# VectorE merges GpSimd's sums, gathers in six slots, and the block-diagonal x0 placed by DMA

## The chip, the cores and the metric

The kernel runs on one core of a Trainium2 chip. The metric is the time of one execution on the device in microseconds; of several runs the median counts. The engines are named as in the profile: PE is TensorE, DVE is VectorE, ACT is ScalarE, POOL is GpSimd, and SP is the queue from which most DMAs are issued. Gathers are issued from POOL.

## The reference

512 samples have 39 fields each. Every field picks one row of 16 numbers from its own table. On these 39 x 16 values a compressed interaction network of three layers runs, and a small dense network follows. All values are fp32.

```python
e = stack([tbl_f[ids[:, f]] for f in range(39)], axis=1)      # (512, 39, 16)
x0 = xk = e
for W in (f0, f1, f2):                                        # (39*39, 128), (128*39, 128), (128*39, 128)
    z = einsum('bfd,bgd->bfgd', x0, xk).reshape(b, f * g, d)
    xk = einsum('bpd,pm->bmd', z, W)
    outs.append(xk)
z = sum(concatenate(outs, axis=1), axis=-1)                   # (512, 384)
h = concatenate([z, dense_ctx], axis=1)
h = maximum(h @ W_top1 + b_top1, 0); h = maximum(h @ W_top2 + b_top2, 0)
y = h @ W_top3
```

## The kernel before

**Tiles and steps.** A tile is 8 samples with their 16 values each: 128 pairs (sample, value). Three tiles make a step, 64 tiles make 22 steps, the last with one tile. Each engine has its instruction stream written out by hand: two steps outside a loop, a hardware loop over pairs of steps, and two steps behind it (`run_steps`). Every engine waits on semaphores where it needs another's result, and works strictly in the order in which its stream is written. Buffers come in twos, by the parity of the step (`par`) or of the tile (`tp`).

**Getting x0.** POOL gathers a step's rows with 8 indirect DMAs (L349), two steps ahead; `take_rows` (L337) copies the indices first. SP's `spread` (L284) waits for a step's gathers, writes them to a scratch in DRAM (L294), waits for that, waits until the products of the step before are made (`pairs_ready`, L299), and loads two layouts: `x0_rep` (L303) and the 1.2 MB `x0_shifted` (L312). PE transposes the gathered rows (L675), and ACT copies them to `x0_rows` (L425), which has one row per pair (sample, value) and a column per field, and a column of ones.

**Layer 1, one step ahead.** DVE multiplies `x0_rep` by `x0_shifted` in 7 pieces (L539), PE sums them with the weights `w0` (L686), ACT rounds the result to `x1_hi` (L433), DVE makes the rest `x1_lo` (L546) and the sum r0 (L552). These steps stand among the chunks of the step before, at the places `AT_MULTIPLY` and `AT_SUM` (ten chunks to a tile, counted over the three tiles).

**Layer 2, per tile.** The 39 fields are ten chunks of four (the last of three). For each chunk PE makes y = x1 times the weights of four fields, 512 columns wide, as three matmuls of split numbers (L698 to L700), in one of five PSUM banks. Each 128 columns are then to be multiplied by the field's column of `x0_rows`, and all are to be added up. `KIND` says who does that: chunks 2, 5 and 8 DVE multiplies and adds into `acc_v` in one instruction per field, out of PSUM (L576). The other seven ACT multiplies (L460): chunk 0 straight into `acc_v`, chunk 1 straight into `acc_g`, and five into `prod`. Of these, chunks 3, 6 and 9 DVE adds to `acc_v`, in two halves each (L585), and chunks 4 and 7 POOL adds to `acc_g` (L370). At the tile's end `acc_g` is folded from four lanes of 128 to one on POOL (L377, L380). DVE folds `acc_v` once at the tile's end (L591) and once more in the next tile after chunk 2 (`fold_again`, L597); after chunk 3 `make_x2` (L605) adds both sums to x2.

**Layer 3.** It is wanted only summed over the 16 values, so S = sum over the values of x0 times x2 will do. PE makes it by one product of x2 with `x0_diag` (L708), after chunk 8 of the next tile; `x0_diag` has x0 of the tile's 8 samples side by side, each in its own 16 partitions and zeros elsewhere, 8 x 40 columns. POOL makes it by multiplying with a mask (L359), at the start of each tile's work. ACT copies S out (L439). Behind the loop PE multiplies S by the third weights, and the dense network follows.

**POOL's stream in a step**: `take_rows` for the step two ahead; then for each tile the x0_diag product, the add of chunk 4, the add of chunk 7, and two folds. `GATHERS_AT` puts the gathers before these adds: three and one in the first tile, three and one in the second, none in the third.

## Time and profile before

| | |
|---|---|
| runs shown | 736.7, 737.4 and 743.51 us, median 737.4 us |
| the profiled execution's own time | 730.63 us |
| its span in the profile | 728.3 us |
| mean granted clock of PE | 0.991 |

The profile is that of one execution, on the one core; its own time is a little below those of the runs. Times in a trace count from the start of the span. In a table of waits and in idle times, the engine behind the arrow is the one whose work came last by the trace. Matmuls are pipelined: two that follow without a wait start closer together than one lasts.

### The profile page before, as it was taken

What the parts mean: (1) busy time and instruction counts of PE and PEld (TensorE: products, weight loads), DVE (VectorE), ACT (ScalarE), POOL (GpSimd) and SP (SyncE); (2) the same over time, 40 slices, a digit from 0 to 9 for tenths busy, and PEclk for the clock granted to TensorE, in tenths of its full rate; (3) what the DMA queues carried; (4) which work ended last, traced back from release to release, by engine and by line L of the source; (5) the groups of instructions that cost most, each with busy time, mean ns of one, the idle gap of its engine ahead of it and who ended that gap; (6) DMA issues with size and microseconds to landing.
All of it is one profiled execution on the core that took longest, in us unless ns stands there. A gap on an engine that the chain in (4) does not pass through costs nothing.

```text
span 728.3 us, 13595 instructions
## 1 busy us (share of the span) xinstructions
PE 654.8 (90%) x2599; PEld 479.2 (66%) x2599; DVE 652.8 (90%) x1591; ACT 548.2 (75%) x1895; POOL 546.2 (75%) x536
## 2 busy tenths in 40 slices
PE   0879989998989998998998998999799999999998
PEld 0657766766766765776676676677577667776663
DVE  3278999999999899899999989989989998899792
ACT  3069777886977977888797797787688778698781
POOL 6656987887698798688788879869868886765530
PEclk9999999999999999999999999999999999999999
DMA  5342021120211202202012020220211202101200
GB/s 198 111 141 86 5 86 48 43 87 6 82 23 66 85 3 86 86 3 86 23 65 83 6 85 7 81 85 3 86 53 35 86 8 81 57 30 56 86 0 1
DMA packets 18455, 42.66 MB, mean 59 GB/s; under 512 B 5581, under 2 KB 14454, under 8 KB 15851
## 3 DMA queue, kind: packets, MB, share of 16 engines
q1 hardware_dynamic: 12804, 41.10, 16.3%
q0 software_dynamic: 5632, 1.35, 2.0%
q8 instruction: 7, 0.11, 0.1%
q14 instruction: 12, 0.10, 0.0%
HBM read 40.42 MB, written 2.00 MB: 58 GB/s over the span
## 4 chain that ended last, share of the span: by engine, by line
PE 40%; POOL 17%; issue 15%; DVE 13%; DMA 9%; ACT 4%; SPq 1%; DVEq 1%; POOLq 0%; ACTq 0%
PE y_ps L698 9%; PE y_ps L699 9%; PE y_ps L700 9%; POOL gathered L349 8%; PE x_ps L686 6%; DMA x_shifted<-x_scratch 6%; POOL acc_g L370 6%; DVE acc_v L576 4%; ACT prod L460 3%; DVE acc_v L585 3%; DVE s_lo L651 3%; PE s_ps L708 2%; DMA gathered<-in_table,rows_now 2%; POOL acc_g L377 2%; DVE pairs L539 1%
## 5 line engine op out<-in xcount | busy, mean ns | idle before, releaser
L460 ACT ACTIVATE prod<-y_ps,x_rows 128x128 f32<-128x128 f32 x1216 | 338.6, 385 | 72.6 <-PE y_ps L700 58.9
L698 PE MATMUL y_ps<-w_hi,x_hi 128*128 128x512 f32 (+1 forms) x640 | 312.3, 488 | 25.5 <-DVE acc_v L576 20.1
L699 PE MATMUL y_ps<-w_lo,x_hi 128*128 128x512 f32 (+1 forms) x640 | 251.2, 392 | 0.0
L700 PE MATMUL y_ps<-w_hi,x_lo 128*128 128x512 f32 (+1 forms) x640 | 250.5, 391 | 0.0
L349 POOL DMA_INDIRECT gathered<-in_table,rows_now x176 | 213.9, 1215 | 46.6 <-issue 43.9
L585 DVE TENSOR_TENSOR acc_v<-acc_v,prod 128x256 f32<-128x256 f32 (+1 forms) x384 | 219.8, 611 | 23.0 <-ACT prod L460 21.9
L370 POOL TENSOR_TENSOR acc_g<-acc_g,prod 128x512 f32<-128x512 f32 x128 | 174.7, 1365 | 81.3 <-ACT prod L460 78.8
L576 DVE SCALAR_TENSOR_TENSOR acc_v<-y_ps,x_rows,acc_v 128x128 f32<-128x128 f32 x768 | 214.1, 337 | 2.1 <-PE y_ps L700 2.1
L698 PEld LDWEIGHTS y_ps<-w_hi,x_hi 128*128 128x128 f32 x640 | 121.4, 190 | 85.6 <-DVE acc_v L576 43.1
L699 PEld LDWEIGHTS y_ps<-w_lo,x_hi 128*128 128x128 f32 x640 | 122.1, 191 | 38.9 <-issue 0.7
L700 PEld LDWEIGHTS y_ps<-w_hi,x_lo 128*128 128x128 f32 x640 | 121.5, 190 | 26.0
L686 PE MATMUL x_ps<-pairs,w 117*128 117x384 f32 (+1 forms) x308 | 122.1, 480 | 5.8 <-DVE pairs L539 5.8
L539 DVE TENSOR_TENSOR pairs<-x_rep,x_shifted 117x384 f32<-117x384 f32 (+1 forms) x154 | 105.8, 689 | 17.1 <-DMA x_shifted<-x_scratch 16.8
L460 ACT ACTIVATE acc_v<-y_ps,x_rows 128x128 f32<-128x128 f32 x256 | 73.2, 376 | 14.9 <-PE y_ps L700 14.1
L460 ACT ACTIVATE acc_g<-y_ps,x_rows 128x128 f32<-128x128 f32 x256 | 74.1, 393 | 2.3 <-PE y_ps L700 1.7
L686 PEld LDWEIGHTS x_ps<-pairs,w 117*128 117x128 f32 x308 | 58.0, 191 | 20.1 <-issue 5.8
L708 PE MATMUL s_ps<-x_diag,x 128*128 128x320 f32 x128 | 47.9, 456 | 18.5 <-DVE x L605 18.5
L439 ACT ACTIVATE S<-s_ps 128x320 f32 (+1 forms) x64 | 28.7, 448 | 39.8 <-PE s_ps L708 37.5
L359 POOL TENSOR_TENSOR x_diag<-x_rows,mask_sb 128x320 f32<-128x320 f32 x64 | 55.5, 867 | 0.2
L377 POOL TENSOR_TENSOR acc_g<-acc_g 128x256 f32<-128x256 f32 x64 | 51.6, 806 | 5.0
L591 DVE TENSOR_TENSOR acc_v<-acc_v 128x256 f32<-128x256 f32 x64 | 51.6, 807 | 1.5
L708 PEld LDWEIGHTS s_ps<-x_diag,x 128*128 128x128 f32 x128 | 23.0, 191 | 30.8 <-DVE x L605 15.2
(68 smaller groups left out, 352.1 us busy)
## 6 DMA issues: line engine op xcount, KB each, us to landing
x_shifted<-x_scratch SPq DMA_DIRECT2D x21, 1228.5 KB
x_rep<-x_scratch SPq DMA_DIRECT2D x22, 175.5 KB
gathered<-in_table,rows_now POOLq DMA_INDIRECT x176
S<-in_w SPq DMA_DIRECT2D x3, 832.0 KB, 9.1
w_raw<-in_w SPq DMA_DIRECT2D x1, 1344.0 KB, 8.6
x_scratch<-gathered SPq DMA_DIRECT2D x22, 58.5 KB
wt_sb<-in_wt SPq DMA_DIRECT2D x1, 768.0 KB, 8.2
w_raw<-in_w SPq DMA_DIRECT2D x1, 768.0 KB, 4.9
```

Of the source, the lines that this page charges most:

```text
L349: nc.gpsimd.indirect_dma_start(out=gathered[:, par, r * DIM:(r + 1) * DIM], out_offset=None, in_=table, in_offset=bass.IndirectOffsetOnAxi ...
L370: nc.gpsimd.tensor_tensor(acc_g[:, tp, 0:width], acc_g[:, tp, 0:width], prod[:, SLOT[c], 0:width], ALU.add).then_inc(g_op, 1)
L377: nc.gpsimd.tensor_tensor(acc_g[:, tp, 0:2 * CROSS], acc_g[:, tp, 0:2 * CROSS], acc_g[:, tp, 2 * CROSS:4 * CROSS], ALU.add).then_inc(g_op, 1)
L460: last = nc.scalar.activation(into[:, i * CROSS:(i + 1) * CROSS], y_bank(c)[:, i * CROSS:(i + 1) * CROSS], ACT.Copy, scale=x0_rows[:, par, ...
L539: nc.vector.tensor_tensor(pairs[0:rows, buf, 0:width], x0_rep[0:rows, 0:width], x0_shifted[0:rows, begin:begin + width], ALU.mult).then_in ...
L576: nc.vector.scalar_tensor_tensor(lane, y_bank(c)[:, i * CROSS:(i + 1) * CROSS], x0_rows[:, par, t, f:f + 1], lane, ALU.mult, ALU.add).then ...
L585: nc.vector.tensor_tensor(acc_v[:, tp, lanes], acc_v[:, tp, lanes], prod[:, SLOT[c], lanes], ALU.add).then_inc(v_op, 1)
L686: mm(out, w0[0:rows, w], pairs[0:rows, buf, 0:width], start=first, stop=final).then_inc(pairs_used, 1)
L698: mm(y, hi, w1_hi[:, w], start=True, stop=False)
L699: mm(y, hi, w1_lo[:, w], start=False, stop=False)
L700: mm(y, lo, w1_hi[:, w], start=False, stop=True).then_inc(y_for_vector if KIND[c] == MULT_V else y_for_scalar, 1)
L708: mm(s_ps[:, 0:SPT * FCOLS], x2[:, tp, :], x0_diag[:, tp, :], start=True, stop=True).then_inc(s_made, 1)
```

## The change

Four edits to the program:

- DVE adds chunks 3, 6 and 9 whole, not in halves (`V_STEPS` 1 for 2). At the end of each tile a new `merge` adds the whole 512 columns of `acc_g` to `acc_v`, once POOL's adds (`g_op`) are done. `fold` moves to the place of `fold_again`, and `make_x2` takes the last two lanes of `acc_v`. POOL's folds are gone.
- `x0_diag` becomes a buffer for two whole steps, cleared once by DVE at the start. SP places each step's x0 in it with 8 copies from `x0_rows`, one per sample of a tile, 16 partitions each (`diag` in SP's stream). ACT, before it overwrites `x0_rows`, and PE, before it makes S, wait for these copies (`diag_loaded`). POOL's product and the mask are gone.
- The gathers stand before all six adds of a step: numbers 4 to 7 of the step two ahead, then numbers 0 to 3 of the step three ahead. Numbers 0 to 3 of step 2 are issued before the loop, and POOL's stream has four steps behind the loop for two.
- SP's stream is ordered anew: `diag(s - 1)` stands before `spread(s)`.

```diff
 PRODUCTS_TO = [sum(k != MULT_V for k in KIND[:c + 1]) for c in range(Y_CHUNKS)]
-V_STEPS = [chunk_fields(c) if KIND[c] == MULT_V else 2 if KIND[c] == ADD_V else 0
+V_STEPS = [chunk_fields(c) if KIND[c] == MULT_V else 1 if KIND[c] == ADD_V else 0
            for c in range(Y_CHUNKS)]
 V_OPS_TO = [sum(V_STEPS[:c + 1]) for c in range(Y_CHUNKS)]
 V_OPS = V_OPS_TO[-1]
 G_OPS_TO = [sum(k == ADD_G for k in KIND[:c + 1]) for c in range(Y_CHUNKS)]
-G_OPS = G_OPS_TO[-1] + 1
+G_OPS = G_OPS_TO[-1]
 
...
 PAIR_BUFS = 3
-GATHERS_AT = [(0, 1, 2), (3,), (4, 5, 6), (7,), (), ()]
+GATHERS_BEGUN = 4
+GATHERS_AT = [(4, 5), (6,), (7,), (0,), (1, 2), (3,)]
 AT_FOLD, AT_X2 = 2, 3
 AT_S = 8
 
 
...
 
-        def run_steps(engine, step):
+        def run_steps(engine, step, last_pairs=1):
 
             step(0, 0, 0)
             step(1, 1, 0)
-            with engine.Fori(1, STEPS // 2 - 1) as k:
+            with engine.Fori(1, STEPS // 2 - last_pairs) as k:
                 step(k * 2, 0, k)
                 step(k * 2 + 1, 1, k)
-            step(STEPS - 2, 0, STEPS // 2 - 1)
-            step(STEPS - 1, 1, STEPS // 2 - 1)
+            for s in range(STEPS - 2 * last_pairs, STEPS):
+                step(s, s % 2, s // 2)
 
...
 
+            def diag(s, par, pair):
+
+                sp.wait_ge(rows_copied, s + 1)
+                sp.sem_inc(sp_waits_over, 1)
+
+                wait(sp, s_made, (s - 1) * GROUPS)
+                sp.sem_inc(sp_waits_over, 1)
+                for b in range(SPT):
+                    rows = slice(b * DIM, (b + 1) * DIM)
+                    sp.dma_start(x0_diag[rows, par, :, b * FCOLS:(b + 1) * FCOLS],
+                                 x0_rows[rows, par, :, :]).then_inc(diag_loaded[par], 16)
+
             spread(0, 0, 0)
             spread(1, 1, 0)
+            sp.wait_ge(diag_cleared, 1)
+            diag(0, 0, 0)
             load_later()
-            with sp.Fori(1, STEPS // 2) as k:
+            diag(1, 1, 0)
+            spread(2, 0, 1)
+            diag(2, 0, 1)
+            spread(3, 1, 1)
+            with sp.Fori(2, STEPS // 2) as k:
+                diag(k * 2 - 1, 1, k - 1)
                 spread(k * 2, 0, k)
+                diag(k * 2, 0, k)
                 spread(k * 2 + 1, 1, k)
+            diag(STEPS - 1, 1, STEPS // 2 - 1)
 
...
 
-            def diag(s, par, t):
-
-                gp.wait_ge(rows_copied, s + 1)
-                n, tp = s * GROUPS + t, (par * GROUPS + t) % 2
-                wait(gp, s_made, n - 1)
-                nc.gpsimd.tensor_tensor(
-                    x0_diag[:, tp, :].rearrange("p (b f) -> p b f", f=FCOLS),
-                    x0_rows[:, par, t, :].unsqueeze(1).to_broadcast([P, SPT, FCOLS]),
-                    mask_sb[:, :].unsqueeze(2).to_broadcast([P, SPT, FCOLS]),
-                    ALU.mult).then_inc(diag_ready, 1)
-
             def add(s, par, t, c):
...
 
-            def fold(s, par, t):
-
-                n, tp = s * GROUPS + t, (par * GROUPS + t) % 2
-                gp.wait_ge(g_op, n * G_OPS + G_OPS - 1)
-                nc.gpsimd.tensor_tensor(acc_g[:, tp, 0:2 * CROSS], acc_g[:, tp, 0:2 * CROSS],
-                                        acc_g[:, tp, 2 * CROSS:4 * CROSS], ALU.add).then_inc(g_op, 1)
-                gp.wait_ge(g_op, n * G_OPS + G_OPS)
-                nc.gpsimd.tensor_tensor(acc_g[:, tp, 0:CROSS], acc_g[:, tp, 0:CROSS],
-                                        acc_g[:, tp, CROSS:2 * CROSS], ALU.add).then_inc(acc_g_ready, 1)
-
             def step(s, par, pair):
 
 
-                ahead = has(s, 2)
-                if ahead:
-                    take_rows(s + 2, par, pair + 1)
                 for t in range(tiles_of(s)):
-                    diag(s, par, t)
                     for i, c in enumerate(c for c in range(Y_CHUNKS) if KIND[c] == ADD_G):
-                        if ahead and i < 2 and GATHERS_AT[t * 2 + i]:
-                            gather(s + 2, par, pair + 1, GATHERS_AT[t * 2 + i])
+                        if i < 2:
+                            at = t * 2 + i
+                            if GATHERS_AT[at][0] >= GATHERS_BEGUN:
+                                if has(s, 2):
+                                    gather(s + 2, par, pair + 1, GATHERS_AT[at])
+                            elif has(s, 3):
+                                if GATHERS_AT[at][0] == 0:
+                                    take_rows(s + 3, 1 - par, pair + 1 + par)
+                                gather(s + 3, 1 - par, pair + 1 + par, GATHERS_AT[at])
                         add(s, par, t, c)
-                    fold(s, par, t)
 
...
             gather(1, 1, 0, range(SPT))
-            gp.wait_ge(mask_loaded, 16)
-            gp.wait_ge(ones_set, 1)
-            run_steps(gp, step)
+            take_rows(2, 0, 1)
+            gather(2, 0, 1, range(GATHERS_BEGUN))
+            run_steps(gp, step, 2)
 
...
         def _(act):
-            def copy_rows(s, par):
+            def copy_rows(s, par, pair):
                 tiles = tiles_of(s)
                 act.wait_ge(transposed, s + 1)
                 wait(act, v_op, (s - 1) * GROUPS * V_OPS)
-                wait(act, diag_ready, (s - 1) * GROUPS)
+                wait(act, diag_loaded[par], pair * SPT * 16)
                 nc.scalar.activation(
...
                     return 0
-                done = lane + 1 if KIND[before] == MULT_V else lane // 2 + 1
+                done = lane + 1 if KIND[before] == MULT_V else 1
                 return V_OPS_TO[before] - V_STEPS[before] + done
...
                     dve.wait_ge(prod_ready, n * PRODUCTS + PRODUCTS_TO[c])
-                    for begin in (0, 2):
-                        end = min(begin + 2, chunk_fields(c))
-                        lanes = slice(begin * CROSS, end * CROSS)
-                        dve.wait_ge(v_op, n * V_OPS + steps_on(end - 1, c))
-                        nc.vector.tensor_tensor(acc_v[:, tp, lanes], acc_v[:, tp, lanes],
-                                                prod[:, SLOT[c], lanes], ALU.add).then_inc(v_op, 1)
+                    lanes = slice(0, chunk_fields(c) * CROSS)
+                    dve.wait_ge(v_op, n * V_OPS + steps_on(chunk_fields(c) - 1, c))
+                    nc.vector.tensor_tensor(acc_v[:, tp, lanes], acc_v[:, tp, lanes],
+                                            prod[:, SLOT[c], lanes], ALU.add).then_inc(v_op, 1)
+
+            def merge(n, tp):
+
+                dve.wait_ge(v_op, (n + 1) * V_OPS)
+                dve.wait_ge(g_op, (n + 1) * G_OPS)
+                nc.vector.tensor_tensor(acc_v[:, tp, :], acc_v[:, tp, :], acc_g[:, tp, :],
+                                        ALU.add).then_inc(folded, 1)
 
             def fold(n, tp):
 
-                dve.wait_ge(v_op, (n + 1) * V_OPS)
+                dve.wait_ge(folded, n * 2 + 1)
                 nc.vector.tensor_tensor(acc_v[:, tp, 0:2 * CROSS], acc_v[:, tp, 0:2 * CROSS],
                                         acc_v[:, tp, 2 * CROSS:4 * CROSS], ALU.add).then_inc(folded, 1)
 
-            def fold_again(n, tp):
-
-                dve.wait_ge(folded, n * 2 + 1)
-                nc.vector.tensor_tensor(acc_v[:, tp, 0:CROSS], acc_v[:, tp, 0:CROSS],
-                                        acc_v[:, tp, CROSS:2 * CROSS], ALU.add).then_inc(folded, 1)
-
             def make_x2(n, tp):
 
                 dve.wait_ge(folded, n * 2 + 2)
-                dve.wait_ge(acc_g_ready, n + 1)
                 wait(dve, s_made, n - 1)
-                nc.vector.tensor_tensor(x2[:, tp, :], acc_v[:, tp, 0:CROSS], acc_g[:, tp, 0:CROSS],
-                                        ALU.add).then_inc(x2_ready, 1)
+                nc.vector.tensor_tensor(x2[:, tp, :], acc_v[:, tp, 0:CROSS],
+                                        acc_v[:, tp, CROSS:2 * CROSS], ALU.add).then_inc(x2_ready, 1)
 
...
                         if c == AT_FOLD and (t or not isinstance(s, int) or s):
-                            fold_again(n - 1, before)
+                            fold(n - 1, before)
                         if c == AT_X2 and (t or not isinstance(s, int) or s):
...
                                 sum_x1(s + 1, 1 - par)
-                    fold(n, (par * GROUPS + t) % 2)
+                    merge(n, (par * GROUPS + t) % 2)
 
             nc.vector.memset(x0_rows[:, :, :, FIELDS:FCOLS], 1.0).then_inc(ones_set, 1)
+            nc.vector.memset(x0_diag[:, :, :, :], 0.0).then_inc(diag_cleared, 1)
             dve.wait_ge(w0_loaded, 32)
...
 
-            def make_s(s, par, t):
+            def make_s(s, par, pair, t):
                 n, tp = s * GROUPS + t, (par * GROUPS + t) % 2
                 pe.wait_ge(x2_ready, n + 1)
-                pe.wait_ge(diag_ready, n + 1)
+                pe.wait_ge(diag_loaded[par], (pair + 1) * SPT * 16)
                 wait(pe, s_copied, n)
-                mm(s_ps[:, 0:SPT * FCOLS], x2[:, tp, :], x0_diag[:, tp, :],
+                mm(s_ps[:, 0:SPT * FCOLS], x2[:, tp, :], x0_diag[:, par, t, :],
                    start=True, stop=True).then_inc(s_made, 1)
```

## Rows read from the trace of the kernel before

**Rows 1.** the page, busy time and share of the span of each engine (x instructions)

```profile
PE 654.8 (90%) x2599; PEld 479.2 (66%) x2599; DVE 652.8 (90%) x1591; ACT 548.2 (75%) x1895; POOL 546.2 (75%) x536
```

**Rows 2.** busy us of each engine in a stretch, with clock and DMA

```profile
67.00:640.00 573.00, 530.30 (x2121) 393.50 (x2120) 548.22 (x1374) 458.86 (x1644) 467.95 (x459) 0.99 0.17 53
```

**Rows 3.** who waited for whom: total us, times, longest us

```profile
PE y_ps L698 <- DVE acc_v L576: 20.1, 28, 2.1
...
PE s_ps L708 <- DVE x L605: 18.5, 17, 2.6
```

**Rows 4.** timeline of PE, two transposes: start us, us, instruction

```profile
69.01 0.26 PE L675 MATMUL rows_ps<-identity_sb,gathered 117*128 117x117 f32 x1
...
639.70 0.26 PE L675 MATMUL rows_ps<-identity_sb,gathered 117*128 117x117 f32 x1
```

**Rows 5.** the chain that ended last, in order of time: start us, us, what

```profile
49.18 0.65 PE x_ps L686 x2
...
50.53 0.23 PE y_ps L698
...
56.72 0.54 PE s_ps L708 x2
```

**Rows 6.** timeline, DVE sums beside POOL sums and gathers

```profile
68.03 1.18 DVE L585 TENSOR_TENSOR acc_v<-acc_v,prod 128x256 f32<-128x256 f32 x2 [0.42 <-ACT prod L460]
...
68.26 0.80 POOL L377 TENSOR_TENSOR acc_g<-acc_g 128x256 f32<-128x256 f32 x1
...
76.13 1.30 POOL L370 TENSOR_TENSOR acc_g<-acc_g,prod 128x512 f32<-128x512 f32 x1
...
76.19 1.67 DVE L539 TENSOR_TENSOR pairs<-x_rep,x_shifted 117x384 f32<-117x384 f32 x1
...
323.31 1.03 POOL L349 DMA_INDIRECT gathered<-in_table,rows_now  x1 [0.19 <-issue]
...
323.70 0.75 DVE L585 TENSOR_TENSOR acc_v<-acc_v,prod 128x256 f32<-128x256 f32 x2
...
668.35 0.91 DVE L585 TENSOR_TENSOR acc_v<-acc_v,prod 128x256 f32<-128x256 f32 x2
...
671.74 0.63 DVE L591 TENSOR_TENSOR acc_v<-acc_v 128x256 f32<-128x256 f32 x1
```

**Rows 7.** DVE by line and shape: xcount | busy us, mean ns | idle before

```profile
L597 DVE TENSOR_TENSOR acc_v<-acc_v 128x128 f32<-128x128 f32 x64 | 18.0, 282 | 0.0
...
L546 DVE TENSOR_TENSOR x_lo<-x_ps,x_hi 128x384 fp32r<-128x384 f32 x21 | 11.4, 544 | 1.8 <-ACT x_hi L433 1.8
```

**Rows 8.** POOL by line: xcount | busy us, mean ns | idle before

```profile
L349 POOL DMA_INDIRECT gathered<-in_table,rows_now x176 | 213.9, 1215 | 46.6 <-issue 43.9 <-ACT prod L460 1.2 <-POOL rows_now L337 0.9
...
L359 POOL TENSOR_TENSOR x_diag<-x_rows,mask_sb 128x320 f32<-128x320 f32 x64 | 55.5, 867 | 0.2
```

**Rows 9.** timeline of POOL, adds of a first tile (one) and a third (two)

```profile
346.71 1.29 POOL L370 TENSOR_TENSOR acc_g<-acc_g,prod 128x512 f32<-128x512 f32 x1
...
364.36 1.30 POOL L370 TENSOR_TENSOR acc_g<-acc_g,prod 128x512 f32<-128x512 f32 x1 [2.89 <-ACT prod L460]
...
367.08 1.29 POOL L370 TENSOR_TENSOR acc_g<-acc_g,prod 128x512 f32<-128x512 f32 x1 [1.43 <-ACT prod L460]
```

**Rows 10.** waits of SP's own queue, the longest

```profile
SPq L287 <- DMA gathered<-in_table,rows_now: 535.7, 22, 29.8
```

**Rows 11.** timeline, DVE at the start and issues on SP's queue

```profile
7.02 1.09 DVE L632 TENSOR_TENSOR w<-S 117x896 f32<-117x896 f32 x1 [6.14 <-DMA S<-in_w_lower]
...
38.81 0.43 SPq L282 DMA_DIRECT2D dense_sb<-in_dense  x1
...
362.31 0.78 SPq L312 DMA_DIRECT2D x_shifted<-x_scratch  x1
```

**Rows 12.** the chain that ended last, two landings before the loop

```profile
31.59 1.94 DMA x_scratch<-gathered
...
34.48 8.22 DMA x_shifted<-x_scratch
```

More of the change, by code:

```diff
@@ L87, with program @@
 PAIR_BUFS = 3
-GATHERS_AT = [(0, 1, 2), (3,), (4, 5, 6), (7,), (), ()]
+GATHERS_BEGUN = 4
+GATHERS_AT = [(4, 5), (6,), (7,), (0,), (1, 2), (3,)]
 AT_FOLD, AT_X2 = 2, 3
 AT_S = 8
-def program(nc, ids, offsets, table, identity, mask, w0_upper, w0_lower, w1, w2, dense, wt1,
+def program(nc, ids, offsets, table, identity, w0_upper, w0_lower, w1, w2, dense, wt1,
             wt1_context, bt1, wt2, bt2, wt3, out):
@@ L112, in program @@
         identity_sb = sb("identity_sb", [GF, GF], f32)
-        mask_sb = sb("mask_sb", [P, SPT], f32)
         w0 = sb("w0", [GF, PAIR_CHUNKS * CROSS], f32)
@@ L137, in program @@
         x0_rows = sb("x0_rows", [P, 2, GROUPS, FCOLS], f32)
-        x0_diag = sb("x0_diag", [P, 2, SPT * FCOLS], f32)
+        x0_diag = sb("x0_diag", [P, 2, GROUPS, SPT * FCOLS], f32)
         x1_hi = sb("x1_hi", [P, 2, GROUPS * P], f32r)
@@ L180, in program @@
         w1_loaded = [sem(f"w1_loaded{i}") for i in range(W1_PIECES)]
-        mask_loaded, mlp_loaded = sem("mask_loaded"), sem("mlp_loaded")
+        mlp_loaded = sem("mlp_loaded")
         w2_loaded = [sem(f"w2_loaded{i}") for i in range(len(W2_LOADS) - 1)]
@@ L192, in program @@
         x0_first_loaded = sem("x0_first_loaded")
-        diag_ready = sem("diag_ready")
+        diag_cleared = sem("diag_cleared")
+        diag_loaded = [sem("diag_loaded0"), sem("diag_loaded1")]
         g_op = sem("g_op")
-        acc_g_ready = sem("acc_g_ready")
         ones_set = sem("ones_set")
@@ L271, in _ @@
             sp.dma_start(w0_raw[1], w0_lower).then_inc(w0_loaded, 16)
-            sp.dma_start(mask_sb[:, :], mask).then_inc(mask_loaded, 16)
             cols = FIELDS * CROSS // W1_PIECES
@@ L474, in step @@
                             if at == AT_ROWS:
-                                copy_rows(s + 1, 1 - par)
+                                copy_rows(s + 1, 1 - par, pair + par)
                             if at == AT_SUM[-1]:
@@ L490, in _ @@
             act.wait_ge(ones_set, 1)
-            copy_rows(0, 0)
+            copy_rows(0, 0, 0)
             round_x1(0, 0)
@@ L644, in _ @@
             run_steps(dve, step)
-            fold_again(TILES - 1, (TILES - 1) % 2)
+            fold(TILES - 1, (TILES - 1) % 2)
             make_x2(TILES - 1, (TILES - 1) % 2)
@@ L726, in step @@
                             if t > 0:
-                                make_s(s, par, t - 1)
+                                make_s(s, par, pair, t - 1)
                             elif not isinstance(s, int) or s > 0:
-                                make_s(s - 1, 1 - par, GROUPS - 1)
+                                make_s(s - 1, 1 - par, pair - 1 + par, GROUPS - 1)
             pe.wait_ge(identity_loaded, 16)
@@ L755, in _ @@
             hidden_before_s(1)
-            make_s(STEPS - 1, 1, LAST_TILES - 1)
+            make_s(STEPS - 1, 1, STEPS // 2 - 1, LAST_TILES - 1)
             pe.wait_ge(prod_ready, TILES * PRODUCTS)
@@ L819 @@
     ids = ids.reshape(STEPS, GROUPS, SPT, FIELDS).transpose(3, 1, 0, 2).reshape(GF, STEPS * SPT)
-    mask = np.zeros((P, SPT), np.float32)
-    mask[np.arange(P), np.arange(P) // DIM] = 1
     upper, lower = pair_layout(x["L0_rec_f0"])
@@ L832 @@
         "in_identity": np.eye(GF, dtype=np.float32),
-        "in_mask": mask,
         "in_w0_upper": upper,
```

## The prediction

> **What bounds the kernel now.** I read the engines' busy shares first: PE and DVE both stand at 90%, POOL and ACT at 75% [rows 1]. Shares do not say who waits for whom, so the loop over steps comes next, by the view of stretches. From 67 to 640 us DVE is busy for 548.22 of 573 us [rows 2]. The table of waits then shows the direction: PE waits for DVE (20.1 us for a PSUM bank that DVE still has to empty, 18.5 us for x2) [rows 3]. So DVE is late and PE pays.
>
> How much PE pays comes from the transposes, one per step. From that of step 2 at 69.01 to that of the last step at 639.70 are 19 steps: 570.69 / 19 = 30.04 us each [rows 4]. What PE alone needs is put together from the chain, where its work stands unbroken: 0.23 us for a 512-wide matmul (three per chunk, so 0.70), 0.65 for one sum of pairs, 0.54 for one S product [rows 5]. A step has 27 full chunks, 3 chunks of three fields (0.525 each), 7 sums, 3 S products and a transpose (0.26): 18.9 + 1.6 + 4.55 + 1.6 + 0.3 = 26.9 us. PE loses 3.1 us per step; the 64 tiles make 21.3 steps, so 66 us is there to be had, and no more.
>
> Why DVE is late is seen in the timeline. A 384-wide DVE product takes 1.67 us when a POOL add began 0.06 us before it, and ends 0.43 us after that add; the PSUM-fed subtraction of the same width averages 0.544 [rows 6, 7]. A DVE sum whose two inputs lie in SBUF stands still while a POOL sum runs. Two DVE adds beside a POOL gather take their usual 0.75 us [rows 6]: gathers block nothing. I went through the DVE sums from 67 to 672 us and counted what each lost over its unblocked time: 100 were held up by POOL's folds or its x0_diag product, 41.6 us together; 84 by POOL's 512-wide adds, 94.8 us (first and last of them at 68.03 and 671.74, and at 76.19 and 668.35 [rows 6]).
>
> **The change, part by part.** *Folds and x0_diag leave POOL.* Of the lost DVE time the 41.6 us belong to instructions that are no longer there: over 20.1 steps, 2.07 us per step back.
>
> *The merge.* DVE gains one 512-wide sum per tile and loses a 128-wide one (0.28 us). A 512-wide sum is not in the loop; the widths 128 and 384 take 282 and 544 ns, 1.02 ns per column, so 0.68 us is my estimate [rows 7]. The second fold becomes the old make_x2 with other operands: nothing. Net +0.40 us per tile, 1.2 per step. It also waits for POOL's second add; behind it on DVE stands the next tile's first product, for whose PSUM bank PE waits. I book no wait, since a second add that starts with its product (367.08 [rows 9]) ends 1.3 us later, while ACT still makes the tile's last product and DVE adds it; without that cover it is the fourth rival. *Whole adds in place of halves:* two halves take 0.75 us, one 512 wide 0.68, so 0.2 us per tile less; but a whole add waits for the last lane of the product before it, and the next product for the whole add, where a neighbour no longer overlaps (two halves of 0.41 by the same line take 0.75, so an overlap is worth 0.08; some two per tile go). I book zero, within 0.2 either way.
>
> *What the adds that stay on POOL block.* This is the unknown. If nothing about their timing changes, DVE still loses 94.8 / 20.1 = 4.7 us per step to them. But their timing is set by what stands before them on POOL. In a step's first tile POOL has the x0_diag product, four gathers, two adds and two folds: 0.87 + 4 x 1.22 + 2 x 1.3 = 8.4 us [rows 8, 9] and on top the folds and the issue of the gathers, about the 10 us that a tile lasts (30.04 / 3), so its adds follow without idle time (346.71) and late, when DVE is at its own sums. In a third tile, which has no gathers, both adds wait for ACT (2.89 and 1.43 us idle [rows 9]) and run while DVE multiplies out of PSUM. Of the 94.8 us, first tiles have 52.6, second 31.4, third 10.8. After the change no tile has more than three gathers and two adds, 3 x 1.22 + 2.6 = 6.3 us. If all tiles did as the third, 3 x 10.8 / 20.1 = 1.6 us per step would remain. One gather still stands between a tile's two adds, so I take the middle.
>
> DVE's own step is then 28.75 (548.22 over 573 / 30.04 = 19.07 steps) - 2.07 + 1.2 = 27.9 us with unchanged collisions and 24.8 with third-tile ones; the middle, 26.3, lies below PE's 26.9. The bound changes to PE.
>
> The Trainium skill (Perfetto Trace Analysis, Optimizing Scalar/DVE Operations) says that moving work between GpSimd and DVE might not help, as they share a read port. By that the sum here would be no gain, the third rival below. The trace agrees that a sum on either engine holds up the other; it does not show that both need the same time for one: POOL's 512-wide adds take 1.3 us [rows 9], DVE's estimate is 0.68.
>
> *The gathers, spread out.* They are the same eight per step, none dearer. Their last one is issued one tile after the start of step s, not at the end of the second tile. SP's spread waits 535.7 us in all for gathers [rows 10]; its loads of x0_shifted follow from there (one is issued at 362.31 us [rows 11]), and one is followed for 8.22 us in the chain [rows 12]. Now the last gather goes out when POOL is through with the first tile, some 9 us in, and is there by 12. The loads then go out when pairs_ready lets them: 18 chunks of 0.70, 5 sums of 0.65 and an S product are 16.4 us, with DVE's lateness 18. They land by 18 + 1.6 + 8.2 = 28, and are wanted after 27 + 4 = 31: enough. At the start nothing moves: the first four gathers of step 2 follow those of step 1 on POOL, where step 0 issued its first three as early.
>
> *x0_diag by DMA.* Eight copies per step on SP's queue. An SP issue takes 0.43 us for a small copy and 0.78 for the big load [rows 11]: 3.4 to 6.2 us per step. Bound from below: nothing, SP waits most of the time. They wait for s_made, which comes after a step's chunk 8 (9 x 0.70 + 0.65 + 0.54 = 7.5 us, with lateness 9), and are issued by 16, ahead of the next spread. The chain shows 1.94 us from scratch write to landing [rows 12]; landed by 18, they are wanted a whole tile after the next step begins, some 35 us later. Queued behind them on SP is the spread, whose gathers arrive at about 12: its scratch write starts up to 4 us later than it could, at 16, and its loads still wait for pairs. Cost zero while 8 issues stay below about 10 us. Two engines wait for the copies: ACT in copy_rows, with all its later products behind it, and PE in make_s, with its next chunks behind; both come a step later than the copies are issued, or more. load_later moves behind the first diag; its data is used after the loop. The clearing of x0_diag on DVE (1920 columns, 2 us at 1.02 ns) falls into 6.14 us of idle time [rows 11].
>
> **The sum.** In today's step DVE is idle 30.04 - 28.75 = 1.3 us: what two in-order streams of unlike tiles lose to each other. I put the same 1.3 on PE's 26.9: 28.2 us, 1.84 less than now, times 21.3 = 39 us. The last tile's chain gains one 512-wide sum, +0.4. The profiled execution took 730.63 us; 691 for it. The median of the runs is 6.8 above it, so **698 us**.
>
> **The rivals.**
> *PE becomes the bound* (forecast): 698, from 674 (all but 3 of the 66 us come back) to 709 (halfway to the next case). Chance 0.60.
> *DVE stays the bound*, since the adds collide as before. For it: 84 of some 120 adds collided, and a DVE that lags keeps lagging. Then the step falls by 2.07 - 1.2 = 0.87 us: 18.6 us, 719. Chance 0.22.
> *What is returned is spent again*: collisions as before, and the whole adds' waits at 0.2 us per tile: 41.6 - 25.6 - 12.8 = 3 us, 734. It needs both bounds on the wrong side. Chance 0.09.
> *Slower: the merge waits for POOL.* It stands at the tile's end and needs the tile's last POOL add, which DVE needed only in chunk 3 of the next tile before. If POOL begins that add only when DVE arrives, every merge waits 1.3 us: 64 x 1.3 = 83, plus 25.6 for the merges, less 41.6 and less the collisions of the second adds (about half of 94.8): +20, 757 us. It decides above (41.6 + 47 - 25.6) / 64 = 1.0 us per tile. Against it: in third tiles the second add starts at once at its product. Chance 0.06.
> *Slower: the eight copies serialize.* The Trainium skill (DMA: Bandwidth & Descriptors, Anatomy of one DMA) gives some 2 us of fixed cost per DMA, most of it completion. If SP passed one copy per 2 us, 16 per step, that sentence would put the loads late. By the rows: with the issue at the scratch write's 1.94 us, the eight end 9 + 15.5 = 24.5 us in, the loads land at 24.5 + 2 + 1.6 + 8.2 = 36, wanted at 31; 5 us per step, 100 us against a gain of 39: about 800. Against it: SP issues follow each other within 0.43 us [rows 11], no copy waits for the one before. Chance 0.03.
>
> **How the numbers follow.** Faster by over 1% (about what a measurement here can tell) are the first two, 0.82, and a little of the third: 0.83. Within 1%: 0.09. Slower: 0.08. The range takes in the first two with their bounds, 674 to 728.
>
> **What would show it.** Right: transposes about 28 us apart; PE's waits for acc_v and x2 under 20 us together; DVE's pair products near 0.55 us; POOL's adds preceded by idle time; merges that begin as the last add of DVE ends. Wrong: merges waiting for POOL's adds, DVE products after DMA waits, S products waiting for x0_diag, or DVE sums still at twice their free time.

## The result, and the profile after

The changed kernel takes 668.15 us (median of 6 runs, 667.06 to 671.3) against 737.05 for the kernel before (6 runs): ratio 0.9088, 95% interval 0.9059 to 0.9116. It is 9% faster. Runs more than 1.5% above the fastest of their kernel are left out of the ratios, so these are not the quotients of the medians. The forecast was 698, its range 674 to 728; the measured time lies below the range. The profiled execution took 671.02 us, its span is 669.0.

The page gives PE 95% of a span that is 59 us shorter, DVE and POOL less than before [rows 1]:

```profile
PE 635.7 (95%) x2599; PEld 480.3 (72%) x2599; DVE 556.6 (83%) x1400; ACT 545.4 (82%) x1895; POOL 383.3 (57%) x344
```

In the loop PE is never idle (the table of stretches: the stretch, its us, busy us of PE, PE's loads, DVE, ACT, POOL, then clock, DMA share, GB/s):

```profile
67.00:570.00 503.00, 503.00 (x2094) 389.49 (x2093) 450.64 (x1191) 449.95 (x1622) 316.10 (x281) 1.00 0.21 60
```

503.00 of 503.00 us stand where 530.30 of 573 stood [rows 2]. The transposes of step 2 and of the last step, on the timeline of PE:

```profile
72.21 0.26 PE L675 MATMUL rows_ps<-identity_sb,gathered 117*128 117x117 f32 x1
...
579.39 0.26 PE L675 MATMUL rows_ps<-identity_sb,gathered 117*128 117x117 f32 x1
```

That is 507.18 / 19 = 26.69 us per step, against 30.04 [rows 4]. Every one of the 19 steps lasts 26.69 or 26.70 us, where before they ran from 28.6 to 31.4: PE alone sets the step now. The loop, from the first to the last chunk of layer 2, went from 634.6 us (34.96 to 669.60) to 568.6 (40.02 to 608.58): 66.0 us less. Of these, 5.1 were given back before the loop and 1.7 behind it.

The table of waits no longer has PE waiting for x2, and for a bank that DVE has to empty 1.3 us stand in place of 20.1 [rows 3]. Instead DVE and POOL wait for ACT's products, and ACT for PE (34.0 us before a product):

```profile
POOL acc_g L379 <- ACT prod L461: 180.5, 88, 7.2
DVE acc_v L584 <- ACT prod L461: 50.7, 98, 1.1
```

SP's queue waits 24.7 us for gathers, not 535.7 [rows 10]. Part of that is its new order, in which it waits for x0_rows first (218.9 us):

```profile
SPq L286 <- DMA gathered<-in_table,rows_now: 24.7, 3, 15.6
```

The groups by line and shape (xcount | busy us, mean ns | idle before) have the new instructions: the merge L591 at the 0.68 us that was estimated for a 512-wide sum, with 4.9 us of idle time before all 64 together; the whole adds L584; POOL's adds L379, with 181.9 us of idle time before them (81.3 in the kernel before).

```profile
L591 DVE TENSOR_TENSOR acc_v<-acc_v,acc_g 128x512 f32<-128x512 f32 x64 | 44.0, 687 | 4.9
...
L584 DVE TENSOR_TENSOR acc_v<-acc_v,prod 128x512 f32<-128x512 f32 x128 | 89.5, 699 | 33.0 <-ACT prod L461 32.7
...
L379 POOL TENSOR_TENSOR acc_g<-acc_g,prod 128x512 f32<-128x512 f32 x128 | 172.7, 1349 | 181.9 <-ACT prod L461 180.5
```

And the timeline shows POOL's adds where they harm little: the first runs while DVE multiplies out of PSUM (L577), the second holds up one product of pairs, 0.95 us in place of 0.55.

```profile
289.30 1.54 POOL L379 TENSOR_TENSOR acc_g<-acc_g,prod 128x512 f32<-128x512 f32 x1 [1.60 <-ACT prod L461]
289.62 1.11 DVE L577 SCALAR_TENSOR_TENSOR acc_v<-y_ps,x_rows,acc_v 128x128 f32<-128x128 f32 x4
...
292.17 1.30 POOL L379 TENSOR_TENSOR acc_g<-acc_g,prod 128x512 f32<-128x512 f32 x1
292.94 0.95 DVE L540 TENSOR_TENSOR pairs<-x_rep,x_shifted 117x384 f32<-117x384 f32 x1
```

### The profile page after: what moved, and what is told of

It reads as the page before. It is cut to its first block, busy times and chain, and to the rows that moved or that the text cites. A ratio compares the mean times of both kernels' runs of the same rounds, so it can differ in the third digit from the quotient of the medians.

```text
span 669.0 us, 13133 instructions
## 1 busy us (share of the span) xinstructions
PE 635.7 (95%) x2599; PEld 480.3 (72%) x2599; DVE 556.6 (83%) x1400; ACT 545.4 (82%) x1895; POOL 383.3 (57%) x344
## 4 chain that ended last, share of the span: by engine, by line
PE 89%; DVE 4%; DMA 3%; POOL 1%; issue 1%; SPq 0%; ACT 0%; DVEq 0%; POOLq 0%
PE y_ps L699 21%; PE y_ps L698 21%; PE y_ps L700 21%; PE x_ps L686 14%; PE s_ps L708 5%; DVE s_lo L651 3%; DMA x_shifted<-x_scratch 2%; POOL gathered L369 1%; PE y_ps L782 1%; DMA gathered<-in_table,rows_now 0%; PE y_ps L770 0%; PE y_ps L772 0%; PE y_ps L771 0%; PE y_ps L748 0%; DVE acc_v L584 0%
## 5 line engine op out<-in xcount | busy, mean ns | idle before, releaser
L698 PE MATMUL y_ps<-w_hi,x_hi 128*128 128x512 f32 (+1 forms) x640 | 307.9, 481 | 2.5 <-DVE acc_v L577 1.3
L379 POOL TENSOR_TENSOR acc_g<-acc_g,prod 128x512 f32<-128x512 f32 x128 | 172.7, 1349 | 181.9 <-ACT prod L461 180.5
L369 POOL DMA_INDIRECT gathered<-in_table,rows_now x176 | 189.2, 1075 | 57.7 <-issue 34.6
L577 DVE SCALAR_TENSOR_TENSOR acc_v<-y_ps,x_rows,acc_v 128x128 f32<-128x128 f32 x768 | 215.3, 342 | 4.9 <-PE y_ps L700 2.5
L584 DVE TENSOR_TENSOR acc_v<-acc_v,prod 128x512 f32<-128x512 f32 (+1 forms) x192 | 135.8, 707 | 51.3 <-ACT prod L461 50.7
L686 PE MATMUL x_ps<-pairs,w 117*128 117x384 f32 (+1 forms) x308 | 123.7, 487 | 6.0 <-DVE pairs L540 6.0
L540 DVE TENSOR_TENSOR pairs<-x_rep,x_shifted 117x384 f32<-117x384 f32 (+1 forms) x154 | 92.7, 603 | 19.7 <-DMA x_shifted<-x_scratch 17.5
L686 PEld LDWEIGHTS x_ps<-pairs,w 117*128 117x128 f32 x308 | 59.2, 194 | 20.5 <-issue 9.2
L591 DVE TENSOR_TENSOR acc_v<-acc_v,acc_g 128x512 f32<-128x512 f32 x64 | 44.0, 687 | 4.9
L708 PE MATMUL s_ps<-x_diag,x 128*128 128x320 f32 x128 | 45.0, 433 | 0.0
L651 DVE TENSOR_TENSOR s_lo<-S,s_hi 128x512 fp32r<-128x512 f32 x39 | 33.3, 924 | 6.6 <-ACT s_hi L511 6.6
L511 ACT ACTIVATE s_hi<-S 128x512 fp32r<-128x512 f32 x39 | 23.8, 626 | 7.8 <-PE y_ps L772 6.7
```

Source lines behind the costliest of these rows:

```text
L369: nc.gpsimd.indirect_dma_start(out=gathered[:, par, r * DIM:(r + 1) * DIM], out_offset=None, in_=table, in_offset=bass.IndirectOffsetOnAxi ...
L379: nc.gpsimd.tensor_tensor(acc_g[:, tp, 0:width], acc_g[:, tp, 0:width], prod[:, SLOT[c], 0:width], ALU.add).then_inc(g_op, 1)
L540: nc.vector.tensor_tensor(pairs[0:rows, buf, 0:width], x0_rep[0:rows, 0:width], x0_shifted[0:rows, begin:begin + width], ALU.mult).then_in ...
L577: nc.vector.scalar_tensor_tensor(lane, y_bank(c)[:, i * CROSS:(i + 1) * CROSS], x0_rows[:, par, t, f:f + 1], lane, ALU.mult, ALU.add).then ...
L584: nc.vector.tensor_tensor(acc_v[:, tp, lanes], acc_v[:, tp, lanes], prod[:, SLOT[c], lanes], ALU.add).then_inc(v_op, 1)
L651: nc.vector.tensor_tensor(s_lo[:, f, :], S[:, f, :], s_hi[:, f % S_BUFS, :], ALU.subtract).then_inc(s_lo_ready, 1)
```

## The experiments

Each kernel was timed beside the kernel before on one chip, and the ratio compares these two; different rows can come from different chips. From each trace I took 19 steps, from the transpose of step 2 to that of the last: their length, DVE's busy time in them, and what of that was being blocked, that is, what DVE's sums of two SBUF inputs lasted beyond their free time (0.28, 0.41, 0.55 and 0.68 us for 128, 256, 384 and 512 columns). The last column is the time in the loop, behind its first steps, at half of PE's clock (a granted clock of 0.50, 1.2 in place of 2.4 GHz), in the one profiled execution. "Theory 1" and "theory 2" are the two rival accounts that an expectation sets against each other.

| kernel | ratio to before (95%) | us per step | DVE busy | of it blocked | half clock, us |
|---|---|---|---|---|---|
| before | 1 | 30.04 | 28.77 | 6.93 | 10.2 |
| merge alone | 0.9466 (0.9335 to 0.9596) | 28.22 | 27.09 | 4.47 | 3.4 |
| copies alone | 1.0012 (0.9945 to 1.0080) | 30.54 | 28.07 | 6.12 | 44.4 |
| gathers alone | 0.9947 (0.9880 to 1.0014) | 30.19 | 28.56 | 6.65 | 34.1 |
| merge, copies | 0.9494 (0.9367 to 0.9621) | 28.39 | 25.28 | 2.60 | 17.1 |
| merge, gathers | 0.9334 (0.9283 to 0.9385) | 28.02 | 27.38 | 4.84 | 0 |
| copies, gathers | 0.9719 (0.9660 to 0.9778) | 29.19 | 27.38 | 5.38 | 20.5 |
| all three (the change) | 0.9088 (0.9059 to 0.9116) | 26.69 | 23.84 | 0.99 | 0 |
| change, halved adds | 0.9145 (0.9063 to 0.9227) | 27.23 | 26.36 | 3.30 | 0 |
| change, one more DVE sum per tile | 0.9204 (0.9143 to 0.9265) | 27.15 | 26.73 | 2.48 | 0 |
| change, two more | 0.9734 (0.9651 to 0.9817) | 28.80 | 28.42 | 2.40 | 0 |
| change, POOL's work put back | 1.0104 (1.0063 to 1.0145) | 30.74 | 28.34 | 5.77 | 0 |
| change, other start | 0.8974 (0.8895 to 0.9053) | 26.69 | 23.83 | 0.99 | 0 |

### The three parts, alone and in twos

*Merge:* `V_STEPS`, `merge`, `fold`, `make_x2` as in the change, and on POOL

```diff
-                    fold(s, par, t)
```

*Copies:* the buffer, its clearing and `diag` on SP's stream as in the change, and on POOL

```diff
-                    diag(s, par, t)
```

*Gathers:* `run_steps(gp, step, 2)`, the four gathers begun before, and

```diff
-GATHERS_AT = [(0, 1, 2), (3,), (4, 5, 6), (7,), (), ()]
+GATHERS_AT = [(4, 5), (6,), (7,), (0,), (1, 2), (3,)]
```

> The kernel before with the first edit alone: whole adds, DVE merges, POOL does not fold. POOL still makes x0_diag, the gathers stand in the first two tiles. Theory 1 (what counts is whether DVE's step with its blocked time falls under PE's 26.7 us; POOL's adds, when they start with their products, fall into DVE's PSUM work and block little): POOL's first tile shrinks from about 10.9 to 9.6 us, its adds still come late there, DVE's step goes to about 27.9, time 715 to 725. Theory 2 (each edit returns what its own POOL work blocked, and costs what it adds): 32.8 us returned, 25.6 spent, 730.

Measured: 700.03 us, ratio 0.9466. Better than either theory. In the 19 steps of before, 29.1 us of blocking fell on DVE sums that began beside or just before a POOL fold; DVE's blocked time fell by 2.46 us per step, 47 us in all, so what stays on POOL blocks less too. The work that DVE took over is 0.8 us per step (22.62 without the blocked time, 21.84 before). This edit has the whole adds in it; what they give here was not measured apart.

> The kernel before with x0_diag by DMA alone; POOL folds, the gathers stand in the first two tiles, SP has its new order. Theory 1: POOL loses 0.87 us per tile, adds in first tiles still late, 715 to 725. Theory 2: 11.5 us returned, 726. If the eight copies cost SP something that shows, slower than 737.

Measured: 744.39 us, ratio 1.0012: nothing gained, so both theories miss, and theory 1 falls in its plain form. DVE's busy time did fall by 0.7 us per step. Two things stand against it. The loads of x0_shifted came late, and PE stood for it (the rows are of the whole trace; from 67 to 640 us it is 10.6 and 7.8 us, against 2.5 and 0.2 in the kernel before):

```profile
DVE pairs L545 <- DMA x_shifted<-x_scratch: 26.9, 11, 12.8
...
PE x_ps L693 <- DVE pairs L545: 12.6, 6, 3.4
```

SP's new order puts the eight copies before the spread, while the gathers stand where they stood. The other thing is the clock: PE's idle time is no longer than before (2.05 us per step against 2.25), but 44.4 us of the loop run at half clock, against 10.2, and PE's busy time is 0.7 us per step longer.

> The kernel before with the gathers over six slots alone. Theory 1: POOL's tiles become even (about 8.9, 7.7 and 8.9 us of work each under a 10 us tile), its adds start nearer to their products, collisions fall by a third or more: 705 to 715. Theory 2: nothing is returned, 737.

Measured: 738.82 us, ratio 0.9947, the interval holds 1, as theory 2 has it. DVE is blocked nearly as before (6.65 us per step). Even POOL tiles alone do not help while POOL has as much to do as before (464 us busy of the 573 from 67 to 640 us, 468 before); that this is the reason is argued. Here too the clock took its part: 34.1 us of the loop at half clock.

> The changed kernel with the gathers as before: in a step's first two tiles four each, none in the third. Theory 1: POOL's first tile has 8.7 us of gathers and adds, the first add of such a tile is late behind three gathers, but the tile ends in time; DVE's step lies just under PE's: 675 to 690. Theory 2: 41.6 returned, 25.6 spent: 721, as the gathers themselves block nothing.

Measured: 701.86 us, between the two theories and no better than the merge alone, although DVE is busy for only 25.28 us of a step of 28.39. Here the bound is no engine's load but the late gathers, in the way of the fourth rival and by late loads (waits of the whole trace: total us, times, longest; of the first row 13.0 us in 10 waits lie between 67 and 600 us, where the change has none):

```profile
DVE pairs L533 <- DMA x_shifted<-x_scratch: 31.0, 14, 12.8
DVE acc_v L584 <- POOL acc_g L378: 14.1, 8, 1.8
```

The second row is the merge waiting for POOL, eight times. A further 17.1 us of the loop run at half clock. Twelve of the 19 steps last 26.7 to 27.1 us, nearly as in the change; the other seven 29.0 to 33.5.

> The changed kernel with POOL still making x0_diag at each tile's start: the merge and the spread gathers without the DMA copies. Theory 1 (DVE's step must fall under PE's 26.7 us; the merge gives the time, the spread gathers bring the loads and POOL's adds in time, the copies matter little): like the changed kernel, 666 to 676. Theory 2 (all three are needed, since POOL's product stands before the tile's first gather and add): 685 to 700, near the merge alone.

Measured: 689.56 us, in theory 2's range. Of the blocked time 6.7 us fall on DVE sums that began beside POOL's x0_diag product and 85.2 on those that began beside, or just before, a POOL add. This split depends on the way of counting: 26 of the latter, with 30.6 us, end only when the next tile's product, which follows the add on POOL, is over too. So the product's share is larger than the 6.7. DVE is full again, 521.28 of 533 us:

```profile
67.00:600.00 533.00, 517.40 (x2114) 390.99 (x2113) 521.28 (x1200) 458.93 (x1636) 413.87 (x339) 1.00 0.19 56
```

> The changed kernel without the merge: POOL folds, DVE adds in halves and folds twice. Theory 1: POOL's folds still hold DVE up at the tile's end, DVE's step stays above PE's: 715 to 735. Theory 2 (POOL's load alone decides, whichever way it is lowered; here it falls by about 0.9 us per tile and is even): about 700.

Measured: 715.73 us, ratio 0.9719, at the lower end of theory 1's range.

What follows from the six: alone the parts give 5.3, 0 and 0.5%, together 9.1 to 9.9 (the change was measured twice, ratios 0.9088 and 0.9012). Taken out of the change, the gathers cost 4.1 to 4.8% of the time before and the copies 2.5 to 3.2%. So the parts do not add up: each of the small two gives its gain only once the others are there.

### The change again

> The changed kernel unaltered, on the same chip as the next three, for comparison: 666 to 671.

Measured: 668.44 us, ratio 0.9012 (0.8925 to 0.9100), step 26.69 us.

### POOL's work without anyone waiting for it

```diff
                         add(s, par, t, c)
+                    for j, cols in enumerate((2 * CROSS, CROSS, SPT * FCOLS)):
+                        nc.gpsimd.tensor_tensor(spare[:, tp, j, 0:cols], fixed[:, 0:cols],
+                                                fixed[:, 0:cols], ALU.add).then_inc(spare_op, 1)
```

> The changed kernel with POOL's old work put back behind each tile's second add, on constants, its results read by nobody: sums 256, 128 and 320 wide, about 2.2 us per tile. Theory 1 (POOL's sums cost time by blocking DVE and by making POOL's adds late, not by any wait for their results): DVE's blocked time rises from 1.0 to 4 us per step or more, DVE's step reaches 27 or more, 680 to 695, near the variant where POOL makes x0_diag. Theory 2 (what mattered was that DVE and PE waited for POOL's results): within 3 us of the changed kernel.

Measured: 747.39 us, ratio 1.0104 to the kernel before: the whole gain is gone, though no result of these sums is used. Theory 2 falls; theory 1 was right on the cause and far too small on the size. DVE's blocked time is 5.77 us per step, and POOL is so late with its adds that the merge waits for it, 1.6 us per step, a wait that the kernel before does not have. So this run shows that POOL's load is what costs the gain, and that it costs it by blocking and by that wait together. The sums also stand in another place than the old ones, all behind the second add. The table of waits:

```profile
DVE acc_v L600 <- POOL acc_g L382: 30.1, 17, 1.8
```

DVE's groups by line and shape, with 961 ns for a whole add where the change has 699:

```profile
L593 DVE TENSOR_TENSOR acc_v<-acc_v,prod 128x512 f32<-128x512 f32 x128 | 123.0, 961 | 5.1 <-ACT prod L470 3.8
```

The timeline of one collision:

```profile
305.34 1.28 POOL L382 TENSOR_TENSOR acc_g<-acc_g,prod 128x512 f32<-128x512 f32 x1
...
305.49 2.61 DVE L593 TENSOR_TENSOR acc_v<-acc_v,prod 128x512 f32<-128x512 f32 x1
...
306.58 2.09 POOL L403 TENSOR_TENSOR spare<-fixed 128x256 f32<-128x256 f32 x3
```

A sum that lasts 0.699 us in the change takes 2.61 here. It ends 1.48 us after the add does; with 0.68 for itself it has stood through the add and the first 0.8 us of the sums put back, about one 256-wide POOL sum (0.80 in [rows 6]).

### Whole adds or halves

```diff
+                    for begin in (0, 2):
+                        end = min(begin + 2, chunk_fields(c))
+                        lanes = slice(begin * CROSS, end * CROSS)
```

(and `V_STEPS` and `steps_on` as before)

> The changed kernel with chunks 3, 6 and 9 added in halves again. The prediction booked zero for whole adds, within 0.2 us per tile either way. DVE has 2.8 us per step to spare, so both theories say within 3 us of the changed kernel; DVE's busy time per step shows the price: +0.2 us per tile is +0.6 per step.

Measured: 678.67 us, 10.2 more than the change on the same chip. The work is 0.2 us per step more (23.06 against 22.85), within what was booked; the blocked time 2.3. So both theories miss it. The timeline has the reason, a second half that begins while a gather runs, with a POOL add next in line:

```profile
294.59 1.11 POOL L369 DMA_INDIRECT gathered<-in_table,rows_now  x1 [0.18 <-issue]
294.75 2.57 DVE L586 TENSOR_TENSOR acc_v<-acc_v,prod 128x256 f32<-128x256 f32 x2
295.73 1.29 POOL L379 TENSOR_TENSOR acc_g<-acc_g,prod 128x512 f32<-128x512 f32 x1
```

Two halves that need 0.75 us [rows 6] last 2.57; the second ends 0.30 us after POOL's add. Of DVE's blocked time in the 19 steps (62.7 us) 61 fall on 37 such sums, which begin beside a gather and end after the add behind it; in the change there are two, 3.7 us.

### How much room DVE has

```diff
                     merge(n, (par * GROUPS + t) % 2)
+                    for j in range(1):                            # or range(2)
+                        nc.vector.tensor_tensor(spare[:, j, (par * GROUPS + t) % 2, :], fixed[:, :],
+                                                fixed[:, :], ALU.add).then_inc(spare_op, 1)
```

> The changed kernel with one more 512-wide sum per tile on DVE, of constants, whose result nobody reads: about 2.0 us per step more, DVE's step 25.7 us against PE's 26.7. If work under PE's step costs nothing: within 3 us of the changed kernel, 666 to 671. If two nearly equal in-order streams lose time to each other, as the prediction booked (1.3 us per step): 680 to 700.

Measured: 676.87 us, between the two expectations. The added work is 1.4 us per step (24.25 against 22.85 without the blocked time), not 2.0, and alone would leave DVE under PE; but the blocked time rises from 0.99 to 2.48, and so DVE reaches 26.73. What two nearly equal streams lose to each other is then read directly: the step is 27.15, so 0.4 us over the longer of the two, not 1.3.

> The changed kernel with two such sums per tile: about 4 us per step more, DVE's step 27.7 us, above PE's 26.7. If the longer of the two alone sets the step: 1 us per step more, 690. If they also lose time to each other: 715 or more.

Measured: 716.16 us, which is what the second expectation names, but not for its reason. DVE is busy for 28.42 us of a step of 28.80, 525.65 of 533 in the loop:

```profile
67.00:600.00 533.00, 520.27 (x2056) 372.78 (x2055) 525.65 (x1274) 445.89 (x1596) 373.05 (x279) 1.00 0.20 56
```

Again the step is 0.4 us over the longer engine; that it is so long is work (3.2 us) and blocking (1.4 more than in the change, no more than with one added sum).

### A faster start

```diff
-WARM_UP = 26
+WARM_UP = 36
...
+            dve.wait_ge(gather_done[0], SPT * 16)
             for i in range(W1_PIECES):
                 dve.wait_ge(w1_hi_ready, i + 1)
```

> The changed kernel with DVE's w1_lo subtractions held back until the first step's gathers have landed, and 36 warm-up products on PE in place of 26. In the changed kernel three of the first eight gathers last 1.86 to 2.24 us in place of 1.0 while those subtractions run, 3.0 us in all. If the subtractions hold the gathers up: the first chunk of layer 2 starts 3 us earlier, and up to 3 more where PE's clock no longer falls before the first sums of pairs: 662 to 665. If gathers are slow there for another reason: 666 to 671.

Measured: 665.84 us against 668.44 for the change on the same chip, 2.6 less; every run of it is below every run of the change there. That is just below the second range and short of the first, so less came of it than the first account has. In the change a gather beside DVE's subtraction lasts 2.24 us, and PE's sums of pairs, after an idle stretch of 3.91 us, run at half clock. The timeline:

```profile
13.46 1.89 DVE L636 TENSOR_TENSOR w_lo<-S,w_hi 128x1664 fp32r<-128x1664 f32 x1 [0.66 <-ACT w_hi L488]
13.98 2.24 POOL L369 DMA_INDIRECT gathered<-in_table,rows_now  x1 [0.30 <-issue]
...
31.10 7.70 PE L686 MATMUL x_ps<-pairs,w 117*128 117x384 f32 x14 [3.91 <-DVE pairs L540]
```

The stretch, with a clock of 0.50 from 30.2 to 37.0:

```profile
30.20:37.00 6.80, 5.90 (x10) 3.21 (x11) 3.51 (x7) 0.00 (x0) 5.05 (x5) 0.50 0.23 51
```

With the subtraction moved, the timeline of the new kernel (its lines are one further down):

```profile
13.38 1.00 POOL L369 DMA_INDIRECT gathered<-in_table,rows_now  x1 [0.30 <-issue]
...
17.09 5.50 DVE L637 TENSOR_TENSOR w_lo<-S,w_hi 128x1664 fp32r<-128x1664 f32 x3 [8.78 <-DMA gathered<-in_table,rows_now]
...
28.11 5.13 PE L687 MATMUL x_ps<-pairs,w 117*128 117x384 f32 x14 [1.12 <-DVE pairs L540]
...
34.45 0.47 PE L699 MATMUL y_ps<-w_hi,x_hi 128*128 128x512 f32 x1 [1.22 <-ACT x_hi L434]
```

Layer 2 starts at 34.45, not at 40.27 as in the change on that chip. Some of the 5.8 us is lost again at once: PE waits 3.9 us in step 0 for the second x0_shifted (1.4 in the change), which is not loaded earlier by as much. What the subtractions and what the warm-up gave was not separated.

## Why the prediction was wrong

**What bounds the kernel: right.** DVE was late and PE paid. PE's own step was put at 26.9 us and is 26.69; the 66 us "to be had, and no more" were had: 634.6 less 568.6 in the loop. That the two figures agree so well is partly luck: the 19 steps gave 63.5, more than the 3.1 us each that was expected, and the first steps less.

**The step that failed is the 1.3 us put on PE's step in the sum.** It took DVE's idle time of before for what two streams always lose to each other. In the change the loss is zero, with 2.85 us of DVE idle in each step; it is 0.4 where DVE is loaded up to PE or beyond (one or two more sums). The 1.3 times 21.3 steps are 28 us, and without them the sum gives 670. That 670 is so near 668.15 has luck in it: 5.1 us at the start and 1.7 behind the loop, booked at 0.4 together, stand against the 9.7 us by which the step from profile to median was off. What DVE's idle time before was, the table of waits shows: DVE waiting in order for ACT's products (20.0 of its 24.8 idle us from 67 to 640; the row is of the whole trace).

```profile
DVE acc_v L585 <- ACT prod L460: 21.9, 40, 1.2
```

Why this was three times the 0.4 us is argued, not shown by itself: in the kernels whose POOL folds, or has the sums put back, DVE is idle for 1.3 to 2.5 us per step; with POOL as in the change and two more sums on DVE it is 0.4.

**The adds that stay: wrong too, but not what set the time.** I took the middle between 4.7 and 1.6 us per step. 0.99 is left, under the lower end. The experiments show that this is no fixed price. Where POOL has idle time, its adds start with their products, beside DVE's PSUM work; where DVE or POOL has more to do, they meet more often. One more DVE sum of 1.4 us brings 1.5 us of blocking, a second one nothing further, halves bring 2.3, and POOL's old work put back brings the blocked time to 5.77 of the 6.93 before. The "gathers block nothing" under it holds for a gather alone; with an add next in line behind the gather it does not, and in the 19 steps of before 31 such sums lost 53.9 us (last section). The third tiles of before, from which the lower end came, were tiles of a late DVE; that this made the lower end too high is argued.

**The median's 6.8 us over the profiled time: wrong to carry over.** After the change the median lies 2.9 us below its profile. This term is why the time fell out of the range: the lower end, 674, had already given up all but 3 of the 66 us, and the profiled 671.02 plus 6.8 would lie inside. With PE never stopped there is no fall of the clock in the loop. The kernel before has three such falls there in its profile, and variants of its speed have up to ten. That its runs differ by the time they spend at half clock shows in their mean granted clocks: 0.993 in a run of 731.24 us, 0.977 in one of 744.57 (on another chip). The six runs of the change lie between 0.992 and 0.997, and its profile is of one at 0.992.

**Merge: right.** Booked +1.2 us per step, measured +1.0 with the whole adds in it (22.85 against 21.84); no wait for POOL, as booked. With POOL's lateness left in (merge and copies, or POOL's work put back), it does wait, 14.1 and 30.1 us: the fourth rival is real and was one edit away. The Trainium skill (Perfetto Trace Analysis, Optimizing Scalar/DVE Operations) has it that moving work between GpSimd and DVE might not help; here the merge with the whole adds gives 5.3% by itself, and the measurement decides.

**Whole adds: booked at zero, worth 10 us.** I priced their length and their waits, not that a second half begins beside a gather with a POOL add next in line, and then stands through both.

**Gathers and copies: right on their own cost, wrong as a list of separate terms.** The eight copies of a step go out in 5.2 us in most steps (booked 3.4 to 6.2), nobody waits for them, and from 67 us on DVE never waits for a load. But alone each gives nothing, and taken out of the change they cost 4.1 to 4.8% (gathers) and 2.5 to 3.2% (copies) of the time before.

**The start: wrong.** Where "nothing moves" was booked, layer 2 begins 5.1 us later: three gathers, not two, met DVE's subtractions, and PE's first sums, after the longer idle stretch, ran at half clock.

**The rivals.** PE became the bound, as the forecast's own case has it, but at 668 us where that case had 674 to 709. None of the others came. The second is nearest to what two more DVE sums make of the change (716.16 us, DVE busy all but 0.4 us of the step); the fifth has no support: eight copies go out in 5.2 us, and in the change no engine waits for one.

## What to carry to other kernels

When the sums of two engines hold each other up, a total of busy times and blocked times says little: in this kernel the blocking depended on whether each had slack, and it fell and grew with that. Ask which engine gets clear of the bound after the change, and if one does, do not book idle time of before on it. Parts of such a change that give nothing alone may each be needed; test them by taking them out of the whole.

## What the runs showed of the hardware

**A stall of PE can cost twice.** With the gathers alone PE stands idle for 2.02 us and then runs at 0.50 of its clock, 1.2 GHz, for 3.4 us; matmuls that start 0.23 us apart at full clock start 0.43 to 0.44 apart there. The timeline:

```profile
86.95 0.64 PE L705 MATMUL y_ps<-w_hi,x_hi 128*128 128x512 f32 x1 [2.02 <-DVE acc_v L583]
87.39 0.63 PE L706 MATMUL y_ps<-w_lo,x_hi 128*128 128x512 f32 x1
```

And the stretch:

```profile
87.20:90.60 3.40, 3.40 (x8) 2.32 (x8) 3.37 (x11) 1.14 (x4) 1.80 (x2) 0.50 0.03 2
```

This comes ten times in the loop of that kernel, 34.1 us at half clock, so some 17 us lost, as an estimate (half of that time); with the copies alone 44.4 us, some 22 lost; in the kernel before 10.2, some 5. The difference is part of why these two parts show nothing by themselves. Not every such stall is followed by it: that kernel's loop has 17 of 1.5 to 2.1 us, and behind one of 2.04 us at 569.7 the clock stays at 1.00.

**A gather before a POOL add makes the block longer.** In the row of the halved adds the second DVE half starts while a gather still runs, 0.65 us before POOL's add begins, and yet ends after it: 2.23 us for 0.41 of work. In the kernel before, single folds of DVE lost up to 1.87 us to an add of 1.3 in the same way. A gather with no add behind it held up nothing [rows 6]: of the DVE sums in the 19 steps of before that met a gather alone, none lost as much as 0.1 us. Why is open.

**A gather is held up by a DVE subtraction** of two SBUF inputs: 1.86 to 2.24 us beside it in the change, 1.00 at the same place when the subtractions are moved, and then 1.50 to 1.78 at their new place. The block goes both ways.
